# A fused attention and expert layer: maxima run five blocks ahead instead of six, and a setup in another order

**Profile.** How to read it: one execution, slowest core, us unless ns; L and a number is a source line. 1 busy time by engine, 2 the same in 40 slices (tenths; PEclk the granted TensorE clock), 3 DMA queues, 4 the chain that set the end, 5 groups by cost and what they waited for, 6 DMA issues and landing times.

```text
span 1452.6 us, 31911 instructions
## 1 busy us (share of the span) xinstructions
PE 1428.2 (98%) x11180; PEld 636.0 (44%) x11180; DVE 1334.1 (92%) x1910; ACT 1190.8 (82%) x2382; POOL 178.4 (12%) x288
## 2 busy tenths in 40 slices
PE   7999999999999999999999999999999999999988
PEld 5655444434474444444444444444444444444426
DVE  6689999999957999999999999999999999999806
ACT  3653389889878999999989898989898989999990
POOL 5333322200011111111110000000010000000110
PEclk9999999999999999999999999999999999999999
DMA  5875343437363354333333343233333533332323
GB/s 183 274 206 144 73 81 79 77 44 137 49 203 89 64 102 84 63 61 63 64 52 49 49 100 49 42 45 45 47 48 49 107 49 45 46 45 39 71 70 120
DMA packets 80345, 120.08 MB, mean 83 GB/s; under 512 B 28994, under 2 KB 66754, under 8 KB 73282
## 3 DMA queue, kind: packets, MB, share of 16 engines
q1 hardware_dynamic: 74258, 106.34, 37.0%
q0 software_dynamic: 3072, 8.39, 2.5%
q10 hardware_dynamic: 2896, 3.62, 0.7%
HBM read 77.67 MB, written 39.71 MB: 81 GB/s over the span
## 4 chain that ended last, share of the span: by engine, by line
PE 94%; ACT 2%; DVE 1%; DMA 1%; issue 1%; SPq 0%; POOL 0%; ACTq 0%; POOLq 0%
PE ps L1298 39%; PE ps L1312 37%; PE ps L1286 5%; PE ps L1214 3%; ACT arena L679 2%; PE ps L1513 2%; PE ps L1215 1%; PE ps L1247 1%; PE ps L1447 1%; PE ps L1239 1%; PE ps L1476 1%; PE ps L1226 1%; PE ps L1402 1%; PE ps L1191 0%; PE ps L1201 0%
## 5 line engine op out<-in xcount | busy, mean ns | idle before, releaser
L1286 PE MATMUL ps<-ks,qs 48*128 48x512 f32 x1984 | 684.6, 443 | 0.0
L1298 PE MATMUL ps<-qs,ks 50*128 50x512 f32 x2048 | 677.5, 435 | 1.2 <-ACT arena L660 0.5
L830 DVE TENSOR_REDUCE arena<-ps 128x1 f32<-128x512 f32 x992 | 657.5, 717 | 7.9 <-PE ps L1286 7.6
L679 ACT ACTIVATE arena<-ps 128x512 f32<-128x512 f32 x1056 | 566.8, 605 | 78.3 <-PE ps L1298 65.7
L833 DVE TENSOR_REDUCE arena<-ps 128x1 f32<-128x1024 f32 x496 | 621.5, 1253 | 1.4 <-PE ps L1286 1.4
L679 ACT ACTIVATE x_sb<-ps 128x512 f32<-128x512 f32 x992 | 535.2, 598 | 54.5 <-PE ps L1298 38.9
L1298 PEld LDWEIGHTS ps<-qs,ks 50*128 50x128 f32 x2048 | 327.4, 184 | 475.1 <-ACT arena L679 155.3
L1286 PEld LDWEIGHTS ps<-ks,qs 48*128 48x128 f32 x1984 | 324.4, 184 | 9.4 <-issue 3.0
L1312 PE MATMUL ps<-arena 128*32 128x256 f32 (+1 forms) x3104 | 307.7, 468 | 5.7 <-ACT arena L679 4.1
L1312 PE MATMUL ps<-x_sb,arena 128*32 128x256 f32 (+1 forms) x2960 | 290.2, 464 | 0.0
L1312 PEld LDWEIGHTS ps<-arena 128*32 128x32 f32 x3104 | 62.4, 108 | 124.5 <-issue 124.5
(11 more groups left out here) (123 smaller groups left out, 656.6 us busy)
## 6 DMA issues: line engine op xcount, KB each, us to landing
qs<-parts_d SPq DMA_DIRECT2D x186, 128.0 KB, 4.4
ks<-parts_d SPq DMA_DIRECT2D x186, 128.0 KB, 5.1
parts_d<-arena SPq DMA_DIRECT2D x64, 256.0 KB, 2.8
xs_d<-arena SPq DMA_DIRECT2D x13, 384.0 KB, 3.5
arena<-xs_d SPq DMA_DIRECT2D x13, 384.0 KB, 3.5
ys_d<-arena SPq DMA_DIRECT2D x13, 384.0 KB, 2.6
x_sb<-in_x SPq DMA_DIRECT2D x2, 2048.0 KB, 13.3
onum_d<-arena SPq DMA_DIRECT2D x124, 32.0 KB
```

Of the source, the lines that this page charges most:

```text
L679: nc.scalar.activation(prob_of(pi, s, kb)[:, c * W:(c + 1) * W], ps[:, bank, :], ACT.Exp, scale=SCALE).then_inc(exp_done[bank], 1)
L830: nc.vector.tensor_reduce(most[head_slot][:, tile, u:u + 1], ps[:, AB + lo, :], AX.X, ALU.max).then_inc(a_reduced[u], 1)
L1286: ins = nc.tensor.matmul(ps[:, AB + c, :], qs[head_slot][ABASE:ABASE + KR, tile * P:(tile + 1) * P].bitcast(F32R), ks[head_slot][ABASE:ABA ...
L1298: nc.tensor.matmul(ps[:, bank, :], ks[s][at:at + KS, kb * P:(kb + 1) * P].bitcast(F32R), qs[s][at:at + KS, c * W:(c + 1) * W].bitcast(F32R ...
```

**Timings so far.**

| what | us |
|---|---|
| median of three runs | 1453.61 |
| lowest, highest | 1453.53, 1454.96 |
| the profiled execution's own time | 1454.34 |
| span of the profiled execution | 1452.6 |
| PE busy | 1428.2 (98%) |
| DVE busy | 1334.1 (92%) |
| ACT busy | 1190.8 (82%) |
| POOL busy | 178.4 (12%) |

**Computes.**

```python
B, L, D, H, Dh = 2, 2048, 256, 16, 16      # attention; experts: E = 8, width 64
xn = layernorm(x)
q, k, v = split(xn @ w_qkv.T)               # 16 heads of 16, rope on q and k
attn = softmax(rope(q) @ rope(k).T * 0.25)
s = (attn @ v) @ w_out.T
e = argmax(xn @ gate_w.T)                   # one expert of 8 for each token
f = (square(relu(xn @ wg[e])) * (xn @ wu[e])) @ wd[e]
return x + s * silu(f)
```

**Change tried.** The maxima run five blocks ahead (`AHEAD = KB + 5`). The reduction over the parts and the transpose of the maxima follow each other in one block: the transpose in its third reduction's turn (`k == 1`) instead of the first turn of the next block (`k == 2`); for the first heads the four small steps go in two turns instead of four. At the front, the matmuls for the counts of experts come ahead of the last block that runs there, without spins behind, and ScalarE copies the counts ahead of the first exponential. In the setup there are 12 warm-up matmuls instead of 20; ScalarE takes the second square root ahead of a copy; the statistics of the third and fourth part of the tiles are spread over the first rotations; and four memsets of GpSimd move behind the additions of tiles 2 to 5.

```diff
-    WARM = 20
+    WARM = 12
-    AHEAD = KB + 6
+    AHEAD = KB + 5
 # ScalarE, setup
             xt_copy(0, 0)
+            root(1)
             xt_copy(0, 1)
-            root(1)
 # ScalarE, exponentials
-                        if isinstance(pi, int) and pi == 0 and s == 0 and kb == 0 and c == 2:
-                            act.wait_ge(counts_done, 1)
-                            nc.scalar.copy(counts, ps[:, PVB, 0:2 * E]).then_inc(counts_out, 1)
...
+            act.wait_ge(counts_done, 1)
+            nc.scalar.copy(counts, ps[:, PVB, 0:2 * E]).then_inc(counts_out, 1)
             exps(0, 0, True)
 # VectorE, setup
             dve.wait_ge(x_loaded[2], 16)
-            statistics(XCUT[2], XCUT[3])
-            moments(2)
-            dve.wait_ge(x_loaded[3], 16)
+            statistics(XCUT[2], XCUT[2] + GT)
             dve.wait_ge(turn_ready, 4)
...
                 if t == 1:
+                    statistics(XCUT[2] + GT, XCUT[3])
+                    moments(2)
+                if t == 2:
                     inverse(2)
-                if t < 2 * GT:
-                    statistics(XCUT[3] + 2 * t, XCUT[3] + 2 * t + 2)
+                    dve.wait_ge(x_loaded[3], 16)
+                if 2 <= t < 2 * GT:
+                    left = NT - XCUT[3]
+                    statistics(XCUT[3] + left * (t - 2) // (2 * GT - 2), XCUT[3] + left * (t - 1) // (2 * GT - 2))
 # VectorE, maxima
-                            if 0 <= k < CUTS:
-                                cut_maxima(k, pi * 2 + (s + 1), 1 - s, s, (pi + 1) * 64)
+                            if 0 <= k < CUTS // 2:
+                                cut_maxima(2 * k, pi * 2 + (s + 1), 1 - s, s, (pi + 1) * 64)
+                                cut_maxima(2 * k + 1, pi * 2 + (s + 1), 1 - s, s, (pi + 1) * 64)
                         elif k == 0:
...
-                        elif k == 2:
+                        elif k == 1:
                             dve.wait_ge(low_ready, pi * 2 + (s + 1 - 2 * FB))
 # GpSimd, setup
-            for i in range(2):
-                for lo in (32, ABASE + 32):
-                    nc.gpsimd.memset(ks[i][lo:lo + 32, :], -1.0).then_inc(first_ones, 1)
-            pool.wait_ge(first_ones, 4)
...
             for t in range(NT):
                 add_turned(t)
+                if 2 <= t < 6:
+                    i, lo = (t - 2) // 2, (32, ABASE + 32)[t % 2]
+                    pool.wait_ge(rope_done, 2 * (t + 1))
+                    nc.gpsimd.memset(ks[i][lo:lo + 32, :], -1.0).then_inc(first_ones, 1)
+                    pool.wait_ge(first_ones, t - 1)
 # TensorE, front of the attention
             for t in range(KB, AHEAD):
                 if t == AHEAD - 1:
+                    pe.wait_ge(own_ready, 1)
+                    nc.tensor.matmul(ps[:, PVB, 0:E], before_b[:], own_b, start=True, stop=True)
+                    nc.tensor.matmul(ps[:, PVB, E:2 * E], ones_b[:], own_b, start=True, stop=True).then_inc(counts_done, 1)
                     pe.wait_ge(loaded[0], 16 * LOADS)
...
                     score_a(t, t // KB, t % KB, c)
-                    if c % 2:
+                    if c % 2 and t < AHEAD - 1:
                         spin(1, PVB)
                 if t == KB + 1:
                     spin(SPIN, PVB)
-            spin(2, PVB)
-            pe.wait_ge(own_ready, 1)
-            nc.tensor.matmul(ps[:, PVB, 0:E], before_b[:], own_b, start=True, stop=True)
-            nc.tensor.matmul(ps[:, PVB, E:2 * E], ones_b[:], own_b, start=True, stop=True).then_inc(counts_done, 1)
             pe.wait_ge(counts_out, 1)
             score(0, 0, 0, QT - 1)
```

**Effect.** About level: a run takes 0.32% less time than it did.

Over eight executions the changed kernel took 1449.15 us (median; 1446.31 to 1453.33), the kernel before 1454.99 us (1453.53 to 1456.04): the medians are 5.8 us apart. The ratio is 0.9968 with a 95% interval of 0.9959 to 0.9977, which makes the changed kernel some 4.7 us faster, where 8 were forecast. In a second session (five executions of the changed kernel, twenty of the kernel before) the ratio was 0.9952 (0.9935 to 0.9968), which is 7.0 us; the medians were 8.4 us apart.

A forecast was written before the change was run, and what follows sets the result against it. From about 200 us on, VectorE's reductions of score maxima and TensorE were taken as always busy, so earlier stages shift everything behind. 5 + 3.5 - 0.5 = 8 us faster gave 1445.5 us, range 1441 to 1450.5.

The forecast's parts named there:

- 5 us from the setup: Setup: memsets out of the opening, earlier second root and statistics moved start the first rotation near 16 instead of 21 us; 5 us kept.
- 3.5 us from the front of the attention: Front of attention: one block without padding takes about 2 us where two took 6.6 up to the fourth score; 3.5 us gained.
- 0.5 us given back in the last pair of heads: Last pair of heads: the block removed from the front comes back where VectorE is idle, costing about 0.5 us.
- the moved memsets would run mostly in GpSimd's idle time: Setup: the memsets lengthen four GpSimd turns by 1.84 us each, mostly in its idle time.
- TensorE's 4.1 us wait: Setup: TensorE's 4.09 us wait for the first rotated tile was to go.
- The shorter warm-up: Kernel start: fewer warm-up matmuls give about 0.7 us more of TensorE's start, counted inside the setup's 5 us.
- TensorE's 4.5 us cut by VectorE's pace: Front of attention: TensorE comes some 4.5 us ahead, but VectorE paces it, so 3.5 us were counted.
- The strongest way to slower: Heads: maxima's transfers land as late as head loads (4.4 us), 0.9 us exposed in some 25 heads: 1468 us; slower overall 0.06.
- the forecast of 6.4: Heads: after the later transpose some 6.4 us remain before the next head's first exponential, enough for a landing near 2 us.

**Why the prediction was right in direction and too large.**

The forecast was 8 us faster, as 5 us from the setup, 3.5 us from the front of the attention, and 0.5 us given back in the last pair of heads. Measured were 4.7 us by the ratio of one session (0.9968, 0.9959 to 0.9977; the medians are 5.8 us apart) and 7.0 us in another (0.9952, 0.9935 to 0.9968; 8.4 us). The direction and its main cause hold. The kernel is faster because TensorE and VectorE come to the long run of heads sooner: in the profiled executions the setup ends at 147.9 instead of 151.6 us, and the front takes 16.1 instead of 20.7 us. The late heads behind it are unchanged (863.27 us for 23 of them in both traces), so that a lead is carried to the end.

**The setup was to give 5 us; between the two profiled executions it gave 3.7, and the step that failed is that the moved memsets would run mostly in GpSimd's idle time.** The early part came as forecast: the first rotation started at 16.4 us, TensorE's 4.1 us wait was gone, and at tile 3 the lead was 6.4 us. Then the memsets pushed GpSimd's additions into the next rotation of VectorE (2.4 instead of 1.4 us for the addition, 1.76 instead of 1.22 us for the rotation), and a scaling of the statistics took 1.23 us, ending with the memset beside it, where it had taken 0.60 us in the kernel before. At tile 6 the lead was 3.8 us. With the memsets alone put back into the opening, that scaling took 0.17 us, tile 6 came 1.3 us and the setup's end 1.5 us sooner (146.4 us, 5.3 us ahead of the kernel before); in the whole kernel's time, 1448.3 us as the median of six, that difference drowns in the spread. The first rotation started at 16.5 us in that run too, and the first rotated tile was turned at 20.9 instead of 20.3 us: the rotations' early start came from the other edits of the setup, and the move of the memsets gave 0.6 us at the first tile and took more than that later. The Trainium skill's page SBUF — State Buffer, section Who interferes with whom, states that VectorE in a mode of two ports, or with two inputs in SBUF beside a GpSimd instruction that reads SBUF, contends with GpSimd for ports, and that the one issued second waits until the first has finished. The trace agrees: the rotation ended at 37.75 us and the addition beside it at 38.33; the scaling that started at 39.00 us ended at 40.23, the memset at 40.19. That the scaling ran in a mode of two ports is not shown.

How much the setup gave also depends on the trace. The shorter warm-up was put at 0.7 us within the 5. In the profiled pair the first projection came 0.5 us sooner (11.51 instead of 11.99 us). But the long warm-up itself took from 6.39 to 7.47 us in three traces: its matmuls take 0.42 us each at first and 0.28 us later, and go over from one to the other at another time in each execution. In a second trace with the old setup the first projection came at 13.08 us and the setup ended at 153.3 us, and against that one the changed setup gave 5.4 us.

**The front was to give 3.5 us, TensorE's 4.5 us cut by VectorE's pace; it gave 4.6, and what VectorE takes back comes later and is more.** With the attention's change alone the front shortened by the same 4.6 us, so the cut of 1 us was misplaced. The four small operations on an early head's maxima, now two and two in a row, wait for one another, and VectorE has no idle time in these heads to hide it. They cost 0.25 us and a little more in each of these heads; by the sixth head's sums TensorE's lead has shrunk by 1.8 us. The sum had no term for these pairs. The forecast of 3.5 us came out near the net of the two (2.8 us) by luck. That the pairs cause the whole 1.8 us is argued from VectorE's lines; no run puts the four separate steps back alone.

**The last pair was to give back 0.5 us; it gave back nothing measurable** (68.22 us before, 68.25 us after for its last two copies of sums).

**The strongest way to slower, transfers of the maxima that land too late, did not occur.** The transpose comes 1.7 us later relative to the next head's first exponential (6.6 instead of 8.3 us remain), near the forecast of 6.4, and the heads take no longer.

By the two traces the work became 3.7 + 4.6 - 1.8 = 6.5 us shorter, which is also the distance between the fastest executions of the second session (1450.7 and 1444.2 us of span). Of the 8 us, 1.5 us were thus missing in the work. About 1.7 of the 6.5 us is, by an estimate, the lower clock behind the old pause in the setup: the next turning came 5.2 us after the first there, and 3.5 us in the changed kernel.

**What the sum had no term for is TensorE's clock, and that takes the rest.** The profiled execution had no fall of the clock within its work, and that is why its span was 8 us shorter: 6.5 us of work, and 1.6 us by a fall at the end of the experts that the profiled execution of the kernel before happened to have. That this span meets the forecast is luck. Of thirteen executions of the changed kernel in both sessions, seven had a mean clock of 0.998 or less. Their thirteen spans average 2.7 us above the shortest of them; twenty of the kernel before average 1.8 us above theirs. By an estimate from these spans 0.9 us of the 6.5 is thus lost on average, which leaves 5.6 us, between the two measured ratios. Traces show what one place costs: 1.6 or 5.9 us at the end of the experts, 1.2 us in the last heads, 3.8 us behind the front. And the 1445.5 us were counted from a median of three, 1453.61 us; over eight executions the same kernel took 1454.99 us.

What stays open is what decides on a fall. They are not due to the shorter warm-up alone: with 20 matmuls instead of 12 the times spread just as much (1446.9 to 1454.5 us in four executions). Four more matmuls in the pause at the end of the experts did not prevent one there (1447.4 to 1457.9 us). The setup's change alone shortened the work by 3.6 us in its trace and left the measured time unchanged within the noise (ratio 0.9995, 0.9985 to 1.0005), with every execution below a clock of 1.000. Whether the new order makes falls likelier, as behind the 2.0 us wait at tile 6, or a small number of executions makes it look so, these runs do not tell.

**What to carry to other kernels.**

Moving an engine's work into its idle time is free only if it shares nothing with the engine that runs beside it; look at whose operations grow longer under it, and count the lead some tiles later, not at the first one. Ahead of a long stretch whose rounds take as long as before, time taken from the front is carried to the end, while small dependent operations put in a row on a saturated engine come back in every round. When executions of one kernel differ by more than the effect, compare stretches between events that both traces have, and name the granted clock beside each time.

**What the runs showed of the hardware that was not expected.**

The granted clock fell with hardly a pause of TensorE near it. With the four memsets of the changed kernel put back into the opening, TensorE is busy for 19.62 of the 20 us around a long fall behind the front; its one longer wait, 0.38 us, ends just ahead of the fall. The columns are the window, its length, the busy time of PE, PEld, DVE, ACT and POOL, the granted clock, DMA share and GB/s:

```profile
160.00:180.00 20.00, 19.62 (x126) 7.34 (x126) 16.33 (x22) 13.90 (x28) 9.45 (x17) 0.74 0.10 34
```

In the changed kernel itself the same stretch, with a wait of 0.37 us at the same place, shows a clock of 1.00 with almost the same busy time:

```profile
160.00:180.00 20.00, 19.63 (x150) 8.26 (x147) 19.63 (x28) 17.65 (x34) 9.68 (x21) 1.00 0.08 27
```

The two have the same program from the front on, though not in the setup. Behind the 2.0 us wait at tile 6 the clock fell in one of five traces, though their programs are the same up to there but for the warm-up; behind the 4.1 us pause of the old setup it fell in both traces that have it (granted clock 0.83 and 0.85 between 20 and 30 us). So some falls differ between executions of the same instructions, and a single trace does not show what a kernel will usually get.
